# Expert jobs ordered by layer instead of by half, with grouped token loads

## The diff under test

Job numbers now mean half = job % 2, layer = job // 2, so the order is: both halves of layer 0, then both halves of layer 1. Job 0 still loads tokens unit by unit; jobs 1 to 3 load five units (320 KB) with one DMA into one of four regions of the tiles that also hold extra weight buffers. PSUM banks of jobs and of the steps after them are assigned anew, the squares for the second routing get a tile of their own, and the whole table `TIMES` is replaced. The work of each unit is the same.

```diff
         def job_of(i):
             job, s = divmod(i, SLOTS)
-            return job, job // 2, job % 2, s
+            return job, job % 2, job // 2, s
...
-        MT_, MA_ = ((1, 1), (2, 3), (2, 2), (2, 2)), ((1, 1), (0, 1), (0, 1), (1, 3))
-        MB_, MO_ = ((7, 7), (7, 4), (7, 7), (7, 4)), ((7, 7), (6, 5), (6, 6), (5, 5))
-        MM_ = (7, 7, 2, 7)
-        MX_, MU_ = (7, 7), (2, 7)
+        MT_, MA_ = ((1, 1), (2, 3), (2, 2), (1, 1)), ((1, 1), (0, 1), (0, 1), (1, 1))
+        MB_, MO_ = ((7, 7), (7, 4), (7, 7), (7, 7)), ((7, 7), (6, 5), (6, 6), (7, 7))
+        MM_ = (7, 7, 2, 3)
+        MX_, MU_ = (7, 5), (6, 7)
...
-        st8, sq = sb("st8", [P, 3, HT]), picked[:, 0]
+        st8, squared = sb("st8", [P, 3, HT]), sb("squared", [P, E])
...
+        XG = 5
+        group_x = [f[:, at:at + XG * E].rearrange("p (s e) -> p s e", e=E) for f, at in zip(flat, (3 * (NW + FF0 // P),) + (NW + FF0 // P,) * 3)]
...
+        def tokens_of(i):
+            if i < SLOTS:
+                return slot_x[i % XB][:], (x_loaded[i % XB], 16 * (i // XB + 1))
+            g, s = divmod(i - SLOTS, XG)
+            return group_x[g % XB][:, s, :], (x_loaded[g % XB], 16 * (len(range(g % XB, SLOTS, XB)) + g // XB + 1))
...
+            def load_group(g):
+                job, half, layer, s = job_of(SLOTS + XG * g)
+                sp.wait_ge(scattered[job % 2], 16 * 2 * HT * (job // 2 + 1))
+                if g < XB:
+                    sp.wait_ge(f_ready, TILES)
+                else:
+                    sp.wait_ge(m_xT_ps, SLOTS + XG * (g - XB + 1))
+                sp.dma_start(group_x[g % XB], xs[half][P * s:P * (s + XG), :].rearrange("(s p) e -> p s e", p=P)).then_inc(x_loaded[g % XB], 16)
...
             def transpose_slots(i):
-                pe.wait_ge(x_loaded[i % XB], 16 * (i // XB + 1))
+                tokens, there = tokens_of(i)
+                pe.wait_ge(*there)
```

More of the change, by code:

```diff
@@ L118 @@
 TIMES = {
-    "m_load_weights": (93, 93.47, 93.94, 152.11, 155.36, 157.89, 166.3, 170.68, 175.4, 180.18, 185.66, 187.77, 197.61, 199.17, 202.26, 211.88, 214.9,
[3 rows of a table removed]
-    "m_load_slots": (135.47, 135.94, 136.41, 136.88, 140.46, 141.52, 148.94, 154.45, 160.73, 163.18, 174.49, 178.25, 179.27, 183.93, 186.55, 257.28,
[3 rows of a table removed]
-    "m_store_slots": (152.62, 156.73, 158.36, 166.77, 173.04, 176.29, 181.07, 187.04, 189.3, 198.5, 200.06, 203.94, 212.35, 215.37, 216.91, 269.6,
[3 rows of a table removed]
-    "f_store": (423.29, 431.72, 452.21, 481.93, 519.08, 530.84, 534.01, 536.19),
@@ L132 @@
-    "p_own_sequences": (7,),
[L133 to L136, removed]
[3 rows of a table removed]
-    "r_mask_scores": (53.01, 62.54, 81.85, 91.05, 121.36, 145.88, 171.82, 193.6),
-    "c1_spread_output": (93,),
-    "l_clear": (117.72,),
-    "f_spread_taps": (118.03, 132.44, 218.78, 221.94),
-    "m_scatter": (123.56, 125.78, 128, 130.22, 245.45, 247.65, 249.85, 252.05, 254.25, 256.47, 258.69, 260.91, 369.21, 371.41, 373.61, 375.81),
@@ L145 @@
[L145 to L149, removed]
[5 rows of a table removed]
-    "p_modulations": (11.4,),
-    "c0_scores": (12.4, 14.69, 37.07, 42.96, 69.71, 93.67, 125.39, 143.64),
@@ L157 @@
-    "p_turn_modulations": (16.6,),
-    "r_turn_weights": (17.52, 19.45),
-    "r_fold_weights": (21.37, 29.83, 56.88, 66.13),
[3 rows of a table removed]
[L163 to L181, removed]
[3 rows of a table removed]
-    "m_biases": (139.27, 247.33, 251.34, 384.32),
-    "m_hidden_b": (144.59, 148.75, 152.68, 159.94, 162.39, 166.81, 176.57, 181.34, 182.95, 190.9, 195.06, 199.61, 207.52, 209.16, 212.32, 264.93,
[3 rows of a table removed]
@@ L190 @@
-    "m_hidden_a": (143.18, 150.54, 151.99, 158.59, 166.11, 169.12, 176.1, 179.99, 181.81, 187.58, 195.67, 197.42, 207.05, 208.5, 211.69, 262.93,
[3 rows of a table removed]
-    "m_slots_out": (151.01, 154.26, 156.79, 165.2, 169.58, 174.3, 179.08, 184.56, 186.67, 196.51, 198.07, 201.16, 210.78, 213.8, 215.34, 267.54,
[3 rows of a table removed]
-    "m_transpose_x": (233.19, 234.04, 234.88, 235.89, 355.14, 357.05, 358.91, 360.45),
-    "m_route": (236.82, 362.02),
-    "m_transpose_u": (331.59, 333.39, 335.58, 336.31, 445.44, 448.9, 450.51, 453.06),
@@ L201 @@
-    "m_gates": (337.57, 454.31),
-    "l_project": (339.03, 342.39, 355.27, 363.91, 446.24, 450.63, 472.39, 475.71),
-    "l_sum_gates": (344.17, 346.67, 357.17, 367.02, 459.18, 460.99, 470.17, 474.17),
-    "l_scores": (344.6, 350.77, 361.54, 370.22, 449.65, 464.19, 477.49, 484.03),
-    "l_times_u": (348.29, 359.28, 368.2, 378.84, 462.16, 468.15, 479.52, 486.81),
-    "l_output": (351.73, 362.13, 370.7, 382.55, 465.12, 470.61, 484.51, 493.53),
[5 rows of a table removed]
-    "f_transpose_x": (390.5, 405.94, 439.19, 452.41, 498.6, 507.12, 520.35, 524.76),
@@ L213 @@
-    "f_bias": (393.35, 408.84, 441, 454.82, 499.26, 509.89, 521, 526.5),
-    "f_hidden": (401.5, 411.68, 441.87, 455.69, 502.45, 511.7, 522.16, 527.36),
-    "f_transpose_yq": (416.25, 425.64, 448.19, 474.74, 515.63, 526.25, 530.86, 534.03),
-    "f_down": (421.65, 428.28, 450.27, 477.97, 518.02, 529.96, 532.13, 535.31),
-    "c0_copy_x": (7.46, 7.74, 32.25, 38.52, 59.39, 77.1, 107.41, 133.41),
+    "m_load_weights": (93, 93.47, 93.94, 165.62, 179.4, 182.37, 184.43, 192.68, 197.37, 205.24, 209.5, 211.35, 217.5, 221.97, 223.52, 227.49, 234.5,
[3 rows of a table added]
@@ new lines @@
+    "m_load_slots": (156.81, 157.28, 157.75, 158.22, 160.45, 161.57, 166.56, 167.4, 180.34, 183.31, 193.62, 195.94, 206.6, 210.86, 212.71),
+    "m_store_slots": (166.09, 179.87, 182.84, 185.96, 193.15, 198.26, 206.13, 210.39, 212.24, 218.39, 222.86, 224.41, 227.96, 234.97, 236.51, 240.22,
[3 rows of a table added]
+    "m_load_group": (228.67, 229.16, 229.65, 287.51, 288, 288.49, 324.75, 325.24, 326.67),
+    "f_store": (421.81, 478.77, 484.67, 498.38, 503.24, 509.02, 517.28, 519.43),
+    "p_own_sequences": (7,),
+    "c0_spread_output": (8.03,),
@@ new lines @@
+    "c0_spread_values": (11.15, 14.36, 40.54, 41.81, 65.29, 77.55, 100.5, 127.19),
+    "c0_spread_keys": (12.2, 13.28, 39.46, 42.86, 64.21, 79.87, 99.42, 126.11),
+    "p_inverse_norms": (22.81,),
[3 rows of a table added]
+    "r_mask_scores": (46.9, 67.22, 90.25, 102.42, 122.94, 154.98, 173.42, 190.26),
+    "c1_spread_output": (93,),
+    "l_clear": (112.78,),
+    "f_spread_taps": (113.09, 118.11, 124.22, 130.75),
+    "m_scatter": (143.64, 147.13, 149.35, 151.57, 216.41, 218.63, 220.85, 223.07, 274.55, 276.75, 278.95, 281.15, 311.87, 314.07, 316.27, 318.47),
@@ new lines @@
+    "m_gather": (241.54, 243.78, 246.02, 248.26, 289.62, 291.86, 294.1, 296.34, 343.3, 345.54, 347.78, 350.02, 406.85, 409.09, 411.33, 413.57),
+    "m_inverse_rms": (264.25, 302.94),
+    "l_bias_x": (287.51, 288.01, 288.5, 288.99, 324.75, 325.25, 325.74, 326.24),
+    "l_spread_gates": (364.52, 366.41, 369.17, 379.09, 430.14, 431.59, 436.45, 440.25),
+    "l_inverse_deviation": (378.04, 389.68, 401.84, 415.81, 450.33, 454.43, 469.46, 478.46),
[5 rows of a table added]
+    "p_modulations": (10.55,),
+    "c0_scores": (13.38, 15.02, 40.64, 44.22, 65.85, 88.01, 109.65, 138.46),
@@ new lines @@
+    "r_turn_weights": (16.92, 18.46),
+    "p_turn_modulations": (19.82,),
+    "r_fold_weights": (20.28, 24.02, 30.48, 32.95),
[7 rows of a table added]
+    "p_turn_rotation": (38.46,),
+    "p_rotations_pe": (40.01,),
+    "r_scores": (42.38, 57.29, 85.71, 93.61, 118.4, 148.6, 168.88, 185.72),
+    "p_rotated_router": (45.17,),
+    "f_mean": (48.72,),
+    "l_turn_weights": (62.41, 64.93, 75.13, 78.85, 87.55, 91.22),
+    "r_times_x": (77.92, 90.29, 102.54, 111.51, 129.76, 165.56, 182.4, 197.18),
+    "r_output": (82.13, 98.98, 112.44, 124.38, 140.3, 170.72, 188.02, 200.58),
@@ new lines @@
+    "r_transpose_x": (88.96, 104.41, 121.11, 130.8, 153.89, 179.21, 194.05, 205.18),
+    "r_rotate": (91.68, 107.63, 123.36, 133.45, 155.91, 180.29, 195.12, 206.06),
+    "l_fold_weights": (96.06, 97.96, 104.53, 110.6),
+    "f_taps_of_all": (115.99, 120.24, 127.94, 131.99),
+    "m_count": (137.69, 212.94, 271.07, 308.28),
+    "m_transpose_gates": (143.86, 225.64, 279.7, 312.25),
+    "m_biases": (144.66, 227.93, 281.68, 313.95),
+    "m_transpose_slots": (160.14, 161.26, 165.43, 167.07, 179.33, 182.21, 192.49, 195.62, 205.05, 209.31, 210.85, 213.71, 218.77, 219.95, 224.98,
[3 rows of a table added]
@@ new lines @@
+    "m_hidden_a": (162.43, 163.88, 177.84, 180.52, 184.24, 193.59, 198.58, 206.3, 207.75, 211.95, 214.62, 217.31, 223.53, 228.9, 230.81, 235.85,
[3 rows of a table added]
+    "m_hidden_b": (161.38, 163.07, 166.49, 179.82, 187.56, 193.12, 194.66, 198.11, 206.76, 211.48, 217.94, 219.42, 224, 229.87, 231.79, 236.31,
[3 rows of a table added]
+    "m_slots_out": (164.52, 178.3, 181.27, 183.33, 191.58, 196.27, 204.14, 208.4, 209.94, 216.4, 220.88, 222.42, 226.39, 233.4, 234.94, 237.64,
[3 rows of a table added]
+    "m_transpose_x": (262.79, 263.51, 264.57, 265.3, 296.49, 298.73, 301.43, 302.39),
@@ new lines @@
```

(184 more changed lines are left out.)

## What the kernel has to compute

```python
x = x + attn0(cond0(x))                 # layer 0: attention within sequences of 32 tokens
h = rotate(x)                           # spectral filter, quaternion rotation
# mixture 0: two of eight experts per token
w = softmax(top2(h @ W_router + b_router))
x = x + sum_e w[:, e] * (relu(h @ W1[e] + b1[e]) @ W2[e] + b2[e])
# mixture 1: routed from the normalised x, two of eight experts, three matmuls each
cw = top2(softmax(rmsnorm(x) @ wg_W + wg_b + genre @ gg_W + gg_b))
u = sum_e cw[:, e] * (relu(relu(x @ W1[e] + b1[e]) @ W2[e] + b2[e]) @ W3[e] + b3[e])
x = x + layernorm(attn1(u) + u)         # layer 1: attention with level weights
x = x + ffn(cond1(x))                   # cross attention block, quantised feed-forward
```

## The kernel as it stood

| what | value |
|---|---|
| time, median of 3 runs | 587.65 us |
| the profiled execution's time / its span | 592.57 us / 590.4 us |
| TensorE matmul busy | 465.2 us (79%) |
| VectorE / ScalarE / GpSimd busy | 51% / 42% / 29% |
| mean granted TensorE clock | 0.884 |
| DMA moved | 62.12 MB, mean 105 GB/s |
| loads of tokens (`slot_x`) | 60 of 64.0 KB |
| loads of weights, all buffers | 60 of 514 KB |

### Profiler output for the unedited kernel

How to read it: one execution, slowest core, us unless ns; L and a number is a source line. 1 busy time by engine, 2 the same in 40 slices (tenths; PEclk the granted TensorE clock), 3 DMA queues, 4 the chain that set the end, 5 groups by cost and what they waited for, 6 DMA issues and landing times.

```text
span 590.4 us, 11797 instructions
## 1 busy us (share of the span) xinstructions
PE 465.2 (79%) x4233; PEld 368.1 (62%) x4233; DVE 302.5 (51%) x767; ACT 247.6 (42%) x711; POOL 170.3 (29%) x210
## 2 busy tenths in 40 slices
PE   3897789995999998325799587786899988677895
PEld 2786678782789876022788576564677835465442
DVE  4657695657654520262123132848523616978674
ACT  3343566443565663011244224433466615253222
POOL 5043152136413100627200500635311050133210
PEclk9897899995899999555899989869899969799888
DMA  7987550000134444603499777102164110000000
GB/s 248 331 219 150 167 137 32 1 2 32 33 99 121 128 120 141 246 15 110 119 291 282 217 207 219 37 1 68 36 174 119 29 41 10 0 6 2 0 6 13
DMA packets 50630, 62.12 MB, mean 105 GB/s; under 512 B 6704, under 2 KB 39664, under 8 KB 50320
## 3 DMA queue, kind: packets, MB, share of 16 engines
q1 hardware_dynamic: 48048, 56.88, 33.3%
q0 software_dynamic: 2048, 4.20, 2.4%
q10 hardware_dynamic: 480, 0.32, 0.2%
HBM read 52.86 MB, written 16.94 MB: 118 GB/s over the span
## 4 chain that ended last, share of the span: by engine, by line
PE 52%; DVE 13%; issue 10%; ACT 6%; another core or an unknown queue 2%; POOL 2%; DMA 1%; SPq 0%; POOLq 0%; DVEq 0%; ACTq 0%
PE PS L881 7%; PE PS L871 5%; PE PS L1466 4%; PE PS L855 4%; PE PS L1434 3%; PE PS L867 3%; PE PS L1861 3%; PE PS L1713 2%; PE PS L1265 2%; DVE arena L1762 2%; PE PS L1251 2%; PE PS L1448 2%; PE PS L847 1%; PE PS L1692 1%
## 5 line engine op out<-in xcount | busy, mean ns | idle before, releaser
L795 POOL DMA_INDIRECT picked<-slots_y,place_u x32 | 30.9, 964 | 54.4 <-DMA slots_y<-slot_y 45.7
L1434 PE MATMUL PS<-featT,rot_wqk 128*128 128x128 f32 x256 | 34.1, 286 | 2.5 <-ACT rot_yT L1536 1.4
L881 PE MATMUL PS<-expert_w,hid 128*128 128x128 f32 x204 | 30.7, 293 | 5.1 <-ACT slot_y L963 2.3
L1434 PEld LDWEIGHTS PS<-featT,rot_wqk 128*128 128x128 f32 x256 | 32.1, 202 | 3.2 <-issue 3.0
L881 PEld LDWEIGHTS PS<-expert_w,hid 128*128 128x128 f32 x204 | 26.9, 202 | 8.8 <-issue 5.7
L937 ACT ACTIVATE slot_xT<-PS 128x128 f32<-128x128 f32 x60 | 16.6, 279 | 35.9 <-PE PS L847 28.1
L1395 POOL TENSOR_TENSOR rot_sh<-rot_sh,const 128x512 f32<-128x512 f32 x16 | 21.3, 1334 | 34.4 <-DVE rot_sh L1566 34.4
L1466 PE MATMUL PS<-rot_W,rot_yT 128*128 128x128 f32 x256 | 30.1, 276 | 0.9 <-ACT rot_yT L1536 0.9
L1466 PEld LDWEIGHTS PS<-rot_W,rot_yT 128*128 128x128 f32 x256 | 29.2, 192 | 1.2 <-ACT rot_yT L1536 1.1
L1202 POOL TENSOR_SCALAR cond_st<-cond_st 128x1 f32<-128x1 f32 x16 | 3.1, 196 | 92.1 <-ACT cond_zn L1310 91.9
L847 PE MATMUL PS<-const,slot_x 128*128 128x128 f32 x60 | 17.6, 298 | 14.1 <-remote 8.0
(11 more groups left out here) (322 smaller groups left out, 1213.2 us busy)
## 6 DMA issues: line engine op xcount, KB each, us to landing
expert_w<-packed SPq DMA_DIRECT2D x30, 514.0 KB, 4.1
rot_qk<-packed SPq DMA_DIRECT2D x15, 514.0 KB, 4.6
slot_x<-slots_x SPq DMA_DIRECT2D x60, 64.0 KB
slots_y<-slot_y SPq DMA_DIRECT2D x60, 64.0 KB
packed<-in_moe_w_dram SPq DMA_DIRECT2D x6, 512.0 KB
...
```

Of the source, the lines that this page charges most:

```text
L795: nc.gpsimd.indirect_dma_start(picked[:, j, n, :], None, ys[half], bass.IndirectOffsetOnAxis(place_u[job % 2][:, j, n:n + 1], 0)).then_inc ...
L881: mm = nc.tensor.matmul(full(bank_of(MO_, i), 2 * P, 3 * P), hid[:, i % 2, c, :], weights(i)[:, lo + E * (c - first):lo + E * (c - first) ...
L1434: mm = nc.tensor.matmul(full(RB + part, P * c, P * c + P), wr[:, part, c, :], featT[:, P * n:P * n + P], start=True, stop=True)
```

## Measured

Change in run time: -2.6%.

The kernel after takes 575.98 us, the median of 4 runs (572.03 to 580.66), against 587.72 us before, 11.7 us less. In a second measurement it took 582.39 us (573.82 to 591.69) against 589.22 us, 6.8 us less. The ratios on record are formed from the faster runs of each kernel alone, since some executions of either come out slower, and are 0.9743 (95% interval 0.9688 to 0.9797) and 0.9819 (0.9765 to 0.9874), where these medians by themselves would give 0.980 and 0.988.

A forecast was written before the change was run, and what follows sets the result against it. The kernel was taken as bound by a dependency chain after job 0, not an engine. 587.65 - 22 (hole) - 3 (clock) + 5 (weights not fetched ahead) = 567.65, about 568 us, 80% range 553 to 586.

The forecast's parts named there:

- The cause of the gain: After job 0, its gathers, combine, routing and scatter delay job 1 by 42.8 us; half 1's 15 units would cover them.
- The size of the hole: TensorE loses about 24 us at 230 to 270 us, waiting after job 0; 22 us of it was forecast saved.
- the price of the cover: Half 0's chain beneath half 1's units, about 46 us against 42.8; only 5 us given back, for weights.
- Weights fetched ahead: Without the hole the nine weight buffers are not full when job 1 starts; units wait, 5 us given back.
- The 3 us for the clock: A few more us saved from TensorE's clock, granted at 0.60 in 230 to 270 us; 3 us in the sum.
- job 3's sharing: Half 0's attention, which used to fill half 1's routing, now shares TensorE with job 3; no size given.
- The rival: Weights, gathers and group loads collide in DMA; jobs 1 to 3's 45 units lose 31 us, about 594 us; slower 0.12.
- the next limit at 0.81: Once expert jobs flow, DMA limits next: 0.81 of the engines' time at 310 to 350 us.
- both holes: The 42.8 us wait between jobs 0 and 1, and job 3's wait for its routing, covered by job 2 likewise.

## Looking back

### Why the prediction held, and which term it had wrong

The forecast was 568 us, range 553 to 586, so 20 us less than before; measured were 575.98 us, against 587.72 us before 12 us less, and 7 us less in the second measurement (582.39 against 589.22 us). The way and the main cause were right, and the gain fell short.

- **The cause of the gain was named rightly.** The forecast said that job 0's gathers, combine, routing and scatter kept TensorE waiting, and that units of the other half would hide them. With the gap between the two jobs' units down from 53.3 to 2.8 us the kernel is faster; with that chain alone put back ahead of job 1, and job order, token groups and banks kept, it took 598.31 us, 1.0141 of the kernel before. The order of the jobs, by hiding the chain, is the main cause of the measured gain: 3.2 to 4.0% hang on it, with about 1% to either side.
- **The size of the hole was right, near enough.** 22 us were forecast for it, and 19 to 23 us hang on it by that run, though the moved steps were not tuned there. The forecast took one job to be about as long as the chain that it covers. The chain grew beneath it from 53.3 to 74.8 us, from job 0's last output to the first of the same half's next job, so that job's first output comes 13.2 us behind the last of the job ahead of it, where that step took 3.4 us before.
- **The term that was mis-sized is the price of the cover.** The forecast took it that the chain costs nothing beneath the units and gave back 5 us, for weights no longer fetched ahead. In the trace after, the engines stall seven times for 2.8 to 7.5 us, 26.8 us in the chain, against three times and 10.9 us before, and each stall begins in a series of indirect DMAs of GpSimd (the gathers and scatters). Behind them TensorE's clock is down: 0.76 at 310 to 350 us. With those DMAs replaced by plain ones of the same bytes on the same queue (so without sorting by expert), the kernel after fell to 533.63 us and the kernel before to 565.72 us; the change would then be worth 6.0%, where it is worth 1.8 to 2.6%. So the indirect DMAs take back some 3.4 to 4.2% of the time, 20 to 25 us. That is the main reason why the gain stayed below the forecast. That they cost more because five of their eight series now start beneath expert units, where one did before, fits the lengths: the plain form shortens jobs 1 to 3 by 29.3 us in the kernel after (179.0 to 149.7 us from first to last outputs), and by 7.6 us in the one before (120.8 to 113.2 us). It is not all: 7.5 of the 26.8 us lie ahead of job 0's first output, and with the chain put back ahead of job 1 there are still 24.9 us of stalls.
- **Weights fetched ahead** were the forecast's reason for the 5 us. The trace after does not bear it out: from 256 to 400 us the one wait of TensorE's matmuls that ends with a DMA is one of 4.1 us, for the first group of tokens of the third job. None is put down to a load of weights, though 14.0 us of TensorE's waits there have no releaser in the profile. Half 1's job of layer 0 took 58.8 us instead of 41.4, and 44.8 us once the DMAs were plain, still with no hole to fetch in: 14.0 of the 17.4 us went with the indirect DMAs. What else makes it longer (34.4 us in the plain kernel before) may be the routing that shares TensorE, VectorE and ScalarE with the units; no run shows it.
- **The 3 us for the clock** cannot be set against one number. TensorE's busy time for the same 4,233 matmuls fell from 465.2 to 458.5 us between the traces, with the mean granted clock at 0.917 instead of 0.884; but at 310 to 350 us the clock fell from 0.96 to 0.76.
- **What the forecast left out:** job 0 ends later (250.9 instead of 234.5 us), probably because the attention of half 1 goes first; 7.1 of these 16.4 us go with the indirect DMAs. Job 3 is stretched from 45.9 to 70.9 us, and is still 64.4 us with plain DMAs; half 0's attention now shares TensorE with it. The forecast had job 3's sharing in words, without a price.
- **The rival** (units 0.7 us slower each, ending at 594 us) had slower units right: from first to last output jobs 1 to 3 took 120.8 us before and 179.0 us after, 1.3 us more for each of the 45 units. Its cause, a collision of bytes, was wrong: over the same work, from the end of job 0 into job 3, the kernel after with plain DMAs moved 247 GB/s instead of 204, with the DMA engines busy for 0.78 of the time instead of 0.68, and did not stall. So DMA, which the forecast named as the next limit at 0.81, was not what held the units up. And both holes closed, 111.1 us between outputs, outweighed it.

The Trainium skill, page "DMA: Bandwidth & Descriptors", section "SWDGE vs HWDGE vs iDMA", says that GpSimd's own software builds the descriptors of DMAs issued from it, direct and indirect alike. The trace agrees: both forms are on the queue named software_dynamic, 2048 packets and 4.20 MB each. What differs between them here is the form, and the places of the rows: 944 ns for one indirect gather and 547 ns for a plain one, and the stalls, which only the indirect form shows.

The Trainium skill, page "TensorE: Matmul & The Clock Gate", part 1, says that the engine's clock is throttled by default and that activity releases it. The trace agrees as far as it goes: in the timeline of the kernel after, TensorE has no matmul from 387.2 to 390.8 us. The granted clock is 0.92 of full speed at 384 to 388 us and 0.50, the lower of its two levels (1.2 GHz), at 388 to 392 us. Eight matmuls of one line take 1.13 us before this stall and 2.04 us right behind it.

```profile
383.33 1.13 PE L890 MATMUL PS<-hid,rot_yT 128*128 128x128 f32 x8 [0.32 <-ACT slot_y L982]
...
391.02 2.04 PE L890 MATMUL PS<-hid,rot_W 128*128 128x128 f32 x8
```
